# Projection and attention in one block, values kept on chip, score products as 64-row tiles of two heads, the shift added by a second product

## The edit

The two functions become one block. V is written straight into a resident tile of all batches, and no longer passes through DRAM. Q and K hold two heads on 128 partitions, 64 rows each, so a score product is a 64-row tile, and the two heads of a pair stand on different row halves. The maxima are written into columns 0, 32, 64 and 96 of a zeroed tile, all 128 rows are turned and negated by ScalarE into `shifts`, and a second 64-row product with a one-hot tile `pick` adds them to the scores in PSUM. Loads of a group wait for the second score product of the ring slot's last user instead of its weighing, and TensorE's steps are unrolled.

```diff
+            def store_parts(b):
+                for n in range(NP):
+                    to = (qd, kd)[n // 2].rearrange("(b j g) s e h q -> b j s g (e h) q", b=B, j=2)[b, n % 2]
+                    for part, (src, done) in enumerate(((hi, hi_done), (lo, lo_done))):
+                        sp.wait_ge(done, NP * b + n + 1)
+                        sp.dma_start(to[part],
+                                     src[:, n].bitcast(F32)).then_inc(part_stored[n], 16)
             def load(at):
+                if at.fixed and at.n % NG == 0 and at.n < RING + 1:
+                    for n in range(NP):
+                        sp.wait_ge(part_stored[n], 16 * 2 * (1 if at.n == 0 else B))
                 if not at.first(RING):
-                    sp.wait_ge(weighed, TT * (at.n - (RING - 1)))
...
-                sp.dma_start(Qf[KP:KP + HG], zero[:]).then_inc(here, 16)
-                sp.dma_start(V[:, at.slot], vd[bass.ds(at.n, 1)].rearrange("a p t e -> (a p) t e")).then_inc(here, 16)
+                    sp.wait_ge(rescored, NE * (at.n - (RING - 1)))
+                rows = lambda a, s0, s1, u: a[bass.ds(at.n, 1), s0:s1, :, u::2].rearrange("a s e h q -> (a s e) h q")
+                here = group_in[at.slot]
+                for u in range(2):
+                    at0 = HALF * u
+                    Qf, Kf = Q[:, at.slot].bitcast(F32), K[:, at.slot].bitcast(F32)
+                    sp.dma_start(Qf[at0:at0 + 2 * DH], rows(qd, 0, 2, u)).then_inc(here, 16)
+                    sp.dma_start(Qf[at0 + 2 * DH:at0 + 3 * DH], rows(qd, 1, 2, u)).then_inc(here, 16)
+                    sp.dma_start(Qf[at0 + 3 * DH:at0 + 4 * DH], rows(qd, 0, 1, u)).then_inc(here, 16)
+                    sp.dma_start(Kf[at0:at0 + 2 * DH], rows(kd, 0, 2, u)).then_inc(here, 16)
+                    sp.dma_start(Kf[at0 + 2 * DH:at0 + 4 * DH], rows(kd, 0, 2, u)).then_inc(here, 16)
+            for b in range(B):
+                store_parts(b)
+                if b == 1:
+                    load(At(0, 0, RING))
...
-                if at.back(1).within(STEPS):
-                    sp.wait_ge(negated, at.n)
-                    slot = at.back(1).slot
-                    sp.dma_start(Q[KP:KP + HG, slot].bitcast(F32),
-                                 repeated(mrow[:, slot], 1, HG)).then_inc(max_in[slot], 16)
...
             def score(at, i):
-                for h in range(2):
-                    hh = 2 * pair + h
-                    last = nc.tensor.matmul(psS[:, pair, h], Q[0:KR, at.slot, hh, qt * P:(qt + 1) * P],
-                                            K[0:KR, at.slot, hh], start=True, stop=True)
+                for u in range(2):
+                    last = nc.tensor.matmul(psS[:, pair, u], Q[main(u), at.slot, pair, qt * P:(qt + 1) * P],
+                                            K[main(u), at.slot, pair], start=True, stop=True)
...
-                    last = nc.tensor.transpose(psO[0:HG, qt * P:(qt + 1) * P], mx[:, at.slot, qt], ident[:])
+                    last = nc.tensor.transpose(psO[:, qt * P:(qt + 1) * P], mx[:, at.slot, qt], ident[:])
...
-            def rescore(at, kt, half):
-                for i in (kt * HG + 2 * half, kt * HG + 2 * half + 1):
+            def rescore(at, kt, pair):
+                banks = [kt * HG + 2 * pair + u for u in range(2)]
+                for u, i in enumerate(banks):
                     if i >= NT:
                         pe.wait_ge(expd, at.n * NE + (i - NT + 1))
...
-                    nc.tensor.matmul(psT[:, i % NT], K[0:KR, at.slot, i % HG, kt * P:(kt + 1) * P],
-                                     Q[0:KR, at.slot, i % HG], start=True, stop=True).then_inc(rescored, 1)
+                    nc.tensor.matmul(psT[:, i % NT], K[main(u), at.slot, pair, kt * P:(kt + 1) * P],
+                                     Q[main(u), at.slot, pair], start=True, stop=False)
+                for u, i in enumerate(banks):
+                    nc.tensor.matmul(psT[:, i % NT], pick[main(u), pair], shifts[main(u), at.slot],
+                                     start=False, stop=True).then_inc(rescored, 1)
...
             def step(at):
                 if finishing:
-                    pe.wait_ge(max_in[f.slot], 16 * f.uses())
+                    pe.wait_ge(shifted, f.n + 1)
...
-            run(pe, step)
+            for b in range(B):
+                project(b)
+            pe.wait_ge(const_in, 16)
+            for n in range(LAST):
+                step(At(0, n, RING))
...
+            def split(b):
+                for n in range(NP):
+                    if b >= 1:
+                        act.wait_ge(part_stored[n], 16 * 2 * b)
+                    act.wait_ge(qk_made, NP * b + n + 1)
+                    nc.scalar.activation(hi[:, n], psS[:, n // 2, n % 2], ACT.Copy).then_inc(hi_done, 1)
...
-                nc.scalar.activation(mrow[:, at.slot], psO[0:HG], ACT.Copy, scale=-1.0).then_inc(negated, 1)
+                nc.scalar.activation(shifts[:, at.slot], psO[:], ACT.Copy, scale=-1.0).then_inc(shifted, 1)
...
-                        nc.vector.tensor_reduce(mx[:, at.slot, qt, 2 * pair:2 * pair + 2], psS[:, pair], AX,
+                        nc.vector.tensor_reduce(mx[:, at.slot, qt, 2 * DH * pair::HALF], psS[:, pair], AX,
                                                 ALU.max).then_inc(maxed, 1)
```

More of the change, by code:

```diff
@@ L67 @@
 RING = 4
-KP = 4 * DH
-KR = 96
+HALF = P // 2
 def repeated(ap, at, count):
@@ L75, in repeated @@
     return ap.unsqueeze(at).broadcast_to(shape[:at] + [count] + shape[at:])
[L78 to L187, removed]
@@ L241, in run_steps, with attend @@
         step(At(0, n, ring))
-def attend(nc, ident_d, Q, K, zero, qd, kd, vd, od, fill, pool, pool_filled, prefetch):
+def attend(nc, xt, wq, wk, wv, ident_d, Q, K, qd, kd, od, fill, pool, pool_filled, prefetch):
     NE = TT * HG
@@ L251, in attend @@
     TILE_PAIRS = TT * HG // 2
+    NP = 4
+    main = lambda u: slice(HALF * u, HALF * (u + 1))
     with ExitStack() as ctx:
@@ L254, in attend @@
         sem = lambda n: ctx.enter_context(nc.semaphore(n))
-        V = sb("a_v", [P, RING, TT, HG * 2 * DH])
-        mrow = sb("a_mrow", [HG, RING, S])
-        mx = sb("a_mx", [P, RING, TT, HG])
+        V = sb("a_v", [P, B, TT, HEADS * 2 * DH])
+        mx = sb("a_mx", [P, RING, TT, P])
         ident = sb("a_ident", [P, P])
+        shifts, pick = sb("a_shifts", [P, RING, S], F32R), sb("a_pick", [P, 2, P], F32R)
         E = sb("a_e", [P, NE, S])
+        hi = sb("a_hi", [P, NP, S], F32R)
+        xT = E[:, 0:B * DC].rearrange("p (b c) s -> p b c s", b=B)
+        Wq, Wk, Wv = (E[:, B * DC + n].rearrange("p (c d) -> p c d", c=DC) for n in range(3))
+        lo = E[:, NE - NP:NE].bitcast(F32R)
         O, On, inv = sb("a_o", [P, S]), sb("a_on", [P, TT, HG, DH]), sb("a_inv", [P, TT, HG])
@@ L264, in attend @@
         const_in = sem("a_const_in")
+        x_in = [sem(f"a_x_in{b}") for b in range(B)]
+        w_in = [sem(f"a_w_in_{n}") for n in "qkv"]
+        v_ones, mx_zero, fill_zero, shift_zero, shift_one = (
+            sem(f"a_{n}") for n in ("v_ones", "mx_zero", "fill_zero", "shift_zero", "shift_one"))
+        qk_made, v_made, hi_done, lo_done, v_done = (
+            sem(f"a_{n}") for n in ("qk_made", "v_made", "hi_done", "lo_done", "v_done"))
+        part_stored = [sem(f"a_part_stored{n}") for n in range(NP)]
         group_in = [sem(f"a_group_in{r}") for r in range(RING)]
-        max_in = [sem(f"a_max_in{r}") for r in range(RING)]
-        scored, maxed, turned, negated = sem("a_scored"), sem("a_maxed"), sem("a_turned"), sem("a_negated")
+        scored, maxed, turned, shifted = (
+            sem(f"a_{n}") for n in ("scored", "maxed", "turned", "shifted"))
         rescored, expd, weighed = sem("a_rescored"), sem("a_expd"), sem("a_weighed")
@@ L270, in attend @@
         inverted = sem("a_inverted")
-        LOADS = 7
-        run = lambda eng, step: run_steps(eng, step, RING, RING, (STEPS - RING) // RING - 1, STEPS + 3)
+        LOADS = 10
+        LAST = STEPS + 3
+        run = lambda eng, step: run_steps(eng, step, RING, RING, (STEPS - RING) // RING - 1, LAST)
         block = ctx.enter_context(nc.Block())
@@ L276, in _ @@
         def _(sp):
-            sp.dma_start(ident[:], ident_d).then_inc(const_in, 16)
+            sp.dma_start(Wq, wq).then_inc(w_in[0], 16)
+            sp.dma_start(xT[:, 0], xt[0]).then_inc(x_in[0], 16)
+            sp.dma_start(Wk, wk).then_inc(w_in[1], 16)
+            sp.dma_start(Wv, wv).then_inc(w_in[2], 16)
+            for b in range(1, B):
+                sp.dma_start(xT[:, b], xt[b]).then_inc(x_in[b], 16)
+            sp.dma_start(ident[:], ident_d).then_inc(const_in, 16)
+            def store_parts(b):
[5 more added lines that the diff above has]
+                                     src[:, n].bitcast(F32)).then_inc(part_stored[n], 16)
@@ L285, in load @@
-                sp.dma_start(Qf[0:2 * DH], rows(qd, 0, 2)).then_inc(here, 16)
```

(150 more changed lines are left out.)

2 lines of the change are left out of this document (removed).

## The computation

```python
x = layernorm(x + attention(x)); x = layernorm(x + cross_attention(x, ctx)); x = layernorm(x + experts(x))

def attention(x, w_q, w_k, w_v, w_o):            # x: 4 x 512 x 256, 16 heads of 16
    q, k, v = (heads_of(x @ w.T) for w in (w_q, w_k, w_v))
    scores = einsum('bqhd,bkhd->bhqk', q, k) * 16 ** -0.5
    weights = softmax(scores, axis=-1)
    return concat(einsum('bhqk,bkhd->bqhd', weights, v)) @ w_o.T
```

## Baseline

| | before |
|---|---|
| median of 3 runs | 1110.6 us (1110.47 to 1117.37) |
| profiled execution, its own time | 1105.71 us |
| its span | 1103.9 us |
| granted TensorE clock, mean | 0.877 |
| busy, of the span | PE 834.4 us, DVE 527.2 us, ACT 429.4 us, POOL 389.8 us |
| DMA | 256.88 MB, mean 233 GB/s |
| a fill of the row pool, from issue to landing | 12.0 us (median of 32) |

### One profiled run, no edit

How to read it: one execution, slowest core, us unless ns; L and a number is a source line. 1 busy time by engine, 2 the same in 40 slices (tenths; PEclk the granted TensorE clock), 3 DMA queues, 4 the chain that set the end, 5 groups by cost and what they waited for, 6 DMA issues and landing times. The chain is left out here.

```text
span 1103.9 us, 17283 instructions
## 1 busy us (share of the span) xinstructions
PE 834.4 (76%) x4098; PEld 571.3 (52%) x4098; DVE 527.2 (48%) x1271; ACT 429.4 (39%) x946; POOL 389.8 (35%) x391
## 2 busy tenths in 40 slices
PE   8718899989997588888977200898888898985491
PEld 4404344434433356564745100787777787874371
DVE  2117575666560324777866730343333343332297
ACT  3502556546555234343341000365454554543011
POOL 5000000000000000046373775477777777777100
PEclk9956999999999699898988655799999999998596
DMA  6989999999985111134131352999999999993591
GB/s 211 264 200 342 333 313 313 349 298 306 352 296 187 58 38 39 58 102 143 68 127 53 128 214 104 286 356 358 344 314 339 335 331 316 318 315 118 209 419 58
DMA packets 116952, 256.88 MB, mean 233 GB/s; under 512 B 28562, under 2 KB 57146, under 8 KB 108496
## 3 DMA queue, kind: packets, MB, share of 16 engines
q1 hardware_dynamic: 96560, 219.08, 60.6%
q0 software_dynamic: 18240, 35.22, 8.7%
q10 hardware_dynamic: 2112, 2.10, 0.6%
HBM read 141.58 MB, written 129.89 MB: 246 GB/s over the span
## 5 line engine op out<-in xcount | busy, mean ns | idle before, releaser
L1458 POOL DMA_INDIRECT contributions<-e_y,e_dest x252 | 245.2, 973 | 102.3 <-issue 58.3
L448 DVE TENSOR_REDUCE a_mx<-a_psS 128x2 f32<-128x1024 f32 x128 | 151.9, 1219 | 123.3 <-PE a_psS L333 122.0
L1590 POOL DMA_INDIRECT row_pool<-rows,places x128 | 128.6, 1005 | 193.5 <-issue 158.8
L1424 DVE COPY e_xt<-e_psx 128x256 f32<-128x256 f32 (+1 forms) x196 | 96.2, 499 | 181.6 <-PE e_psx L1367 177.0
L1378 PE MATMUL e_psg<-e_xt,e_w 128*128 128x128 f32 (+1 forms) x784 | 148.7, 313 | 42.3 <-DVE e_xt L1424 29.8
L425 ACT ACTIVATE a_e<-a_psT 128x512 f32<-128x512 f32 x256 | 131.5, 603 | 103.4 <-PE a_psT L355 103.4
L1445 ACT ACTIVATE e_y<-e_psy,e_weight 128x256 f32<-128x256 f32 x252 | 113.3, 472 | 105.5 <-DVE e_dest L1416 61.0
L1387 PE MATMUL e_psy<-e_w,e_g 128*128 128x256 f32 x504 | 145.2, 389 | 0.0
L1378 PEld LDWEIGHTS e_psg<-e_xt,e_w 128*128 128x128 f32 x784 | 114.4, 195 | 51.1 <-DVE e_xt L1424 32.2
L1367 PE MATMUL e_psx<-c_ident,e_x 128*128 128x128 f32 x504 | 89.6, 279 | 45.2 <-DMA e_x<-row_pool 45.1
L677 POOL MEMSET m_ones<- 128x128 bf16 (+2 forms) x3 | 0.5, 213 | 342.6 <-POOLq L252 342.6
(11 more groups left out here) (217 smaller groups left out, 941.9 us busy)
## 6 DMA issues: line engine op xcount, KB each, us to landing
row_pool<-fill SPq DMA_DIRECT2D x32, 1820.0 KB, 12.0
e_w<-w SPq DMA_DIRECT2D x196, 256.0 KB
e_x<-row_pool SPq DMA_DIRECT2D x140, 140.0 KB
c_c<-contributions SPq DMA_DIRECT2D x16, 1024.0 KB, 14.1
e_x<-row_pool SPq DMA_DIRECT2D x56, 280.0 KB, 4.6
a_k<-k_parts SPq DMA_DIRECT2D x32, 256.0 KB
v_heads<-p_v SPq DMA_DIRECT2D x4, 1024.0 KB, 7.0
a_q<-q_parts SPq DMA_DIRECT2D x16, 256.0 KB
```

Source lines behind the costliest of these rows:

```text
L448: nc.vector.tensor_reduce(mx[:, at.slot, qt, 2 * pair:2 * pair + 2], psS[:, pair], AX, ALU.max).then_inc(maxed, 1)
L1424: nc.vector.tensor_copy(XT[:, at.k % 2, 0:n], psX[:, at.k % 2, 0:n]).then_inc(xt_done, 1)
L1458: nc.gpsimd.indirect_dma_start(out=contrib, out_offset=bass.IndirectOffsetOnAxis(ap=dest[:, page(f) + k:page(f) + k + 1], axis=0), in_=Y[: ...
L1590: nc.gpsimd.indirect_dma_start(out=pool, out_offset=bass.IndirectOffsetOnAxis(ap=place[:, b % 2, t, k:k + 1], axis=0), in_=rows[:, b % 2, ...
```

## Expected

It took DMA at 327 GB/s to bound attention's steps, with TensorE waiting: 35 us from 16 steps plus 25 us at the start make 60 us, giving 1052 us, between 1022 and 1092 us.

## On the chip

New time over old: 1.072, so slower.

| | before | changed |
|---|---|---|
| median of 10 runs | 1113.55 us | 1195.22 us |
| ratio to before | | 1.072, 95% interval 1.068 to 1.0759 |
| span of the profiled execution | 1103.9 us | 1189.1 us |
| second score products: first start to last start | 101.1 to 348.4 us | 191.7 to 433.1 us |

The kernel is 7% slower. The ratio is that of the mean times, and where a kernel ran several times, runs more than 1.5% above its fastest are left out of it.

The account below looks back on a forecast made before the run.

Parts of the forecast that it names:

- 25 us at the start: Change of blocks before attention: TensorE's 29.5 us wait for the first group's values goes, counted as 25 us gained.
- 35 us in: Attention's 16 steps: each falls from 17.2 to 15.0 us, set by DMA moving 4.91 MB at 327 GB/s; 35 us gained.
- the half I took from their busy time: Score products in attention: 92.8 us should halve to about 46 us with two 64-row tiles side by side.
- Row tiles overlap: Attention's score products: two 64-row tiles expected to run side by side, inferred from column tiles overlapping in the weighing products.
- My way to a slower kernel, no overlap: Attention: score products stay at 92.8 us, second ones double, adding 103 against 43 us saved; about 1170 us; slower 0.10.

## Looking back

### Why the prediction was wrong

I forecast 1052 us, 60 us off the 1110.6 us of the kernel before (which is 1051): 25 us at the start of attention and 35 us in its steps. It became 1195 us.

**The main cause is the shape of a store, a cost that the sum put at nothing.** The rewritten stores of the hi and lo parts of Q and K have a destination of 2 x 64 x 512, and run on 2 of 16 DMA engines: share 0.13, 51 GB/s, 164 us for 8.4 MB, where the kernel before moved 195 to 323 GB/s while it stored. The split of the next batch waits for these stores, so the projection waits too, and the second score products start 90.6 us later than before. With each store issued as two of 64 rows, nothing else changed, the changed kernel takes 1080.74 us instead of 1195.22: 3% less than the kernel before, within my range of 1022 to 1092 us and 29 us above the forecast. With the new shape alone put into the kernel before, that kernel goes from 1110.93 to 1246.7 us; with an outermost dimension of 4 it takes 1158.83 us, at a DMA share of 0.26. Two, four and sixty-four in the outermost dimension gave 51, mostly 77 to 105, and 193 GB/s.

The Trainium skill has this in "DMA: Bandwidth & Descriptors", in the paragraph "How many engines (k)": the largest number up to 16 that divides the slowest dimensions of both sides is the number of engines. This case's traces agree at 2 (0.13) and 4 (0.26).

I compared the bytes that an attention step moves before and after, found them fewer, and counted the change of blocks as pure gain. The diff showed the new shape of the projection's stores, and the prediction never priced it.

**The 25 us at the start were right.** I took them from TensorE's wait at the change of blocks. With the stores mended (each issued as two), the first score product starts at 53.0 us instead of 78.0, and the first of the second score products at 75.9 us, 25.2 us ahead of the 101.1 us before. In the changed kernel as it was, that start came at 191.7 us.

**The 35 us in the steps were mis-sized.** I forecast 16 steps, of four heads each, that fall from 17.2 to 15.0 us. The 17.2 us came from the number of VectorE's instructions in one stretch of 100 us. ScalarE negates the row maxima once a step; its first and last start, in the kernel before and in the changed one with its stores mended:

```profile
L408 ACT ACTIVATE a_mrow<-a_psO x16: 586/587/588, 94.0 to 335.5; 4x512 f32<-4x512 f32 x16
...
L392 ACT ACTIVATE a_shifts<-a_psO x16: 597/598/599, 72.6 to 305.6; 128x512 fp32r<-128x512 f32 x16
```

That is 15 steps of 16.1 us before and of 15.5 us after. My own figures for the kernel before, 5.23 MB a step at 327 GB/s, would have given 16.0 us. From the first to the last of the second score products, start and end of the loop included, it is 247.3 and 244.2 us: the loop gained 3 us, not 35. What gain there is may be in part the clock, 0.94 in the mean from 94 to 335 us before, and 1.00 from 90 to 300 us after. That the 15.0 us came near was luck, for I took them from DMA bandwidth: with the fills, three quarters of the traffic, moved behind attention, the DMA share fell from 1.0 to 0.26, and a step in the middle still took 15.5 us.

**The score products save less than the half I took from their busy time.** I let their 92.8 us fall by 46. But the durations of consecutive matmuls overlap in the profile; what a product costs in a full engine is the distance to the next start. In the kernel before, pairs of 96-row products (start, duration):

```profile
186.74 0.62 PE L333 MATMUL a_psS<-a_k,a_q 96*128 96x512 f32 x2
187.20 0.63 PE L355 MATMUL a_psT<-a_q,a_k 96*128 96x512 f32 x2
187.67 0.62 PE L333 MATMUL a_psS<-a_k,a_q 96*128 96x512 f32 x2
188.13 0.60 PE L376 MATMUL a_psO<-a_ident,a_o 128*128 128x128 f32 x4
```

and in the changed kernel with its stores mended, pairs of 64-row tiles:

```profile
182.71 0.50 PE L313 MATMUL a_psT<-a_q,a_k 64*128 64x512 f32 x2
183.04 0.40 PE L316 MATMUL a_psT<-a_shifts,a_pick 64*128 64x512 f32 x2
183.28 0.39 PE L286 MATMUL a_psS<-a_k,a_q 64*128 64x512 f32 x2
183.95 0.98 PE L313 MATMUL a_psT<-a_q,a_k 64*128 64x512 f32 x2 [0.29 <-ACT a_e L412]
...
184.44 0.18 PEld L313 LDWEIGHTS a_psT<-a_q,a_k 64*128 64x128 f32 x1 [0.31 <-ACT a_e L412]
```

Before, pairs start 0.46 to 0.47 us apart, so one product costs 0.23 us, not the 0.45 us of its mean duration. A pair of row tiles costs 0.24 us (183.04 to 183.28): the overlap is full where both tiles may start. Estimated from these starts, eight score pairs save 8 x 0.22 = 1.8 us a step, 28 us in 16 steps. The second score products lose part of it: 0.33 and 0.24 us for a pair and its shifts, against 0.47 us. Often, as in the last two lines, each tile of the pair waits for ScalarE to free its PSUM bank, so the two run one after the other. Of the 256 weight loads of these tiles 101 waited for ScalarE, and TensorE itself sat idle for it 21.2 us in 63 waits.

**Row tiles overlap, as forecast.** With both heads computed on the same row half, a pair took 0.47 us instead of 0.24, a step at full granted clock 18.3 us instead of 15.5, and the kernel 1149.73 us instead of 1080.74. My way to a slower kernel, no overlap, gave 1170 us; the kernel came near that time for a wholly different reason. The Trainium skill says in "TensorEngine Tiling (Array Packing)", section "Overview", that two 64-row tiles give up to twice the speed. The traces agree for the products alone: 0.24 us a pair, against 0.47 us on one row half.

What sets the 15.5 us step after the change isn't settled. It isn't DMA (15.5 us with a share of 0.26), and without the shift product it falls to 13.9 us. An order in which tiles wait less for PSUM banks wasn't tried.

### What to carry to other kernels

When a transfer is rewritten, look at its access pattern as well as its bytes: here stores with an outermost dimension of 2 or 4 kept 2 or 4 of 16 DMA engines busy, and a flat low GB/s at a share of 2/16 or 4/16 was the mark. Price a pipelined product by the distance between starts in the timeline, not by its duration, and read a loop's step from the starts of one instruction that comes once a step, not from counts in one stretch. That a full resource's arithmetic meets the measured step is no proof that it sets the step: take its load away and see.

### What the runs showed of the hardware that was not expected

- Stores with 2, 4 and 64 in the outermost dimension ran at 51, mostly 77 to 105, and 193 GB/s, with DMA shares of 0.13, 0.26 and 0.87.
- A DMA share of 1.0 in attention, at 337 GB/s, cost nothing in the steady loop: with a share of 0.26 a step took the same 15.54 us.
- Two 64-row tiles on the two row halves took 0.24 us together, as much as one 96-row product (0.23 us); on one half a pair took 0.47 us, and a step at a granted clock of 1.00 was 2.8 us longer.
